# A graph layer's edge sum beside a Mamba branch: scan units in pairs, and the boundary moved from group 18 to group 24

## The diff under test

`fill` and `see` each work on both channel halves of one state in one instruction of twice the width, with the row of B or C broadcast over the halves, and the semaphores count pairs. The boundary between the two parts moves from 18 to 24 groups: 192 columns beside the sequence part, 224 beside the 224 units, and six more groups in which VectorE weights 6 of 8 columns. The feeds that GpSimd could have made (for no half: the tuple was empty) are taken out.

```diff
-            pe.wait_ge(self.seens, i + 1)
+            pe.wait_ge(self.seens, i // KT + 1)
...
-            v.wait_ge(self.feeds[m], i // KT + 1)
+            v.wait_ge(self.feeds, i // KT + 1)
             if i >= self.DEEP:
-                v.wait_ge(self.seens, i - self.DEEP + 1)
+                v.wait_ge(self.seens, (i - self.DEEP) // KT + 1)
...
+        pair = lambda a, n, W: a[:, n * KT % self.DEEP:n * KT % self.DEEP + KT, 0:W]
+        both = lambda n, which, W: self.rows[:, n % self.SLOTS, which:which + 1, 0:W].to_broadcast([P, KT, W])
...
-            v.tensor_tensor(self.feed[:, i % self.DEEP, 0:W], self.U[:, self.slot(c), m, 0:W], self.rows[:, n % self.SLOTS, 0, 0:W], ALU.mult).then_inc(self.feeds[m], 1)
...
-            v.tensor_tensor(self.seen[:, i % self.DEEP, 0:W], self.state[:, i % self.DEEP, 0:W], self.rows[:, n % self.SLOTS, 1, 0:W], ALU.mult).then_inc(self.seens, 1)
+            if n >= 2:
+                v.wait_ge(self.scans, (n - 1) * KT)
+            v.tensor_tensor(pair(self.feed, n, W), self.U[:, self.slot(c), :, 0:W], both(n, 0, W), ALU.mult).then_inc(self.feeds, 1)
+
+        def see(n):
+            W = self.cols(self.units[n * KT][0])
+            v.wait_ge(self.scans, (n + 1) * KT)
+            v.wait_ge(self.c_in[n % self.SLOTS], 16 * (n // self.SLOTS + 1))
+            if n >= 2:
+                v.wait_ge(self.sums, (n - 1) * KT)
+            v.tensor_tensor(pair(self.seen, n, W), pair(self.state, n, W), both(n, 1, W), ALU.mult).then_inc(self.seens, 1)
...
         fill(0)
-        fill(1)
         scan(0)
         for i, (c, s, m) in enumerate(self.units):
-            if i + 2 < len(self.units):
-                fill(i + 2)
-            if i + 1 < len(self.units):
+            if m == 0:
+                if i // KT + 1 < SPANS * STATES:
+                    fill(i // KT + 1)
                 scan(i + 1)
-            if c and s == 0 and m == 0:
-                finish(c - 1)
-            see(i)
+            else:
+                if i + 1 < len(self.units):
+                    scan(i + 1)
+                if c and s == 0:
+                    finish(c - 1)
+                see(i // KT)
             yield
...
-    RING, FIRST = 4, 18
+    RING, FIRST = 4, 24
```

More of the change, by code:

```diff
@@ L987 @@
     SLOTS, DEEP = 4, 4
-    POOL_FEEDS = ()
     SMALL = 1.0 / 64
@@ L1022, in __init__ @@
          self.omade, self.oout) = (sem(n) for n in names)
-        self.feeds = [sem(f"feeds{m}") for m in range(KT)]
+        self.feeds = sem("feeds")
         self.units = [(c, s, m) for c in range(SPANS) for s in range(STATES) for m in range(KT)]
@@ L1042, in load_bc @@
         if n >= self.SLOTS:
-            for m in range(KT):
-                sp.wait_ge(self.feeds[m], n - self.SLOTS + 1)
+            sp.wait_ge(self.feeds, n - self.SLOTS + 1)
         sp.dma_start(self.rows[:, n % self.SLOTS, 0, 0:self.cols(c)], self.D["bc"][s, at].partition_broadcast(P)).then_inc(self.b_in[n % self.SLOTS], 16)
         if n >= self.SLOTS:
-            sp.wait_ge(self.seens, (n - self.SLOTS + 1) * KT)
+            sp.wait_ge(self.seens, n - self.SLOTS + 1)
         sp.dma_start(self.rows[:, n % self.SLOTS, 1, 0:self.cols(c)], self.D["bc"][s + STATES, at].partition_broadcast(P)).then_inc(self.c_in[n % self.SLOTS], 16)
@@ L1293, in gpsimd @@
         for i, (c, s, m) in enumerate(self.units):
[L1294 to L1301, removed]
             yield
@@ L1368, in scan, with fill @@
             v.tensor_tensor_scan(self.state[:, i % self.DEEP, 0:W], self.decay[m][:, 0:W], self.feed[:, i % self.DEEP, 0:W], start, ALU.mult, ALU.add).then_inc(self.scans, 1)
[L1370 to L1374, removed]
+        pair = lambda a, n, W: a[:, n * KT % self.DEEP:n * KT % self.DEEP + KT, 0:W]
+        both = lambda n, which, W: self.rows[:, n % self.SLOTS, which:which + 1, 0:W].to_broadcast([P, KT, W])
+        def fill(n):
+            c, s, _ = self.units[n * KT]
+            W = self.cols(c)
             if s == 0:
@@ L1377, in fill @@
             v.wait_ge(self.b_in[n % self.SLOTS], 16 * (n // self.SLOTS + 1))
-            if i >= self.DEEP:
-                v.wait_ge(self.scans, i - self.DEEP + 1)
-            v.tensor_tensor(self.feed[:, i % self.DEEP, 0:W], self.U[:, self.slot(c), m, 0:W], self.rows[:, n % self.SLOTS, 0, 0:W], ALU.mult).then_inc(self.feeds[m], 1)
[L1382 to L1389, removed]
-            v.tensor_tensor(self.seen[:, i % self.DEEP, 0:W], self.state[:, i % self.DEEP, 0:W], self.rows[:, n % self.SLOTS, 1, 0:W], ALU.mult).then_inc(self.seens, 1)
+            if n >= 2:
[8 more added lines that the diff above has]
+            v.tensor_tensor(pair(self.seen, n, W), pair(self.state, n, W), both(n, 1, W), ALU.mult).then_inc(self.seens, 1)
         def finish(c):
```

## The program it belongs to

```python
h = jax.nn.leaky_relu(s_src[src] + s_tgt[tgt], 0.2)          # per edge and head
attn = exp(h - max) / segment_sum(exp(h - max), tgt)
agg = jax.ops.segment_sum(proj[src] * attn[:, :, None], tgt)
...
dA = jnp.exp(dt[:, :, None] * A)                              # 3125 x 256 x 16
dBx = (dt * xc)[:, :, None] * Bm[:, None, :]
def step(h, t):
    dA_t, dBx_t, C_t = t
    h = dA_t * h + dBx_t
    return (h, h @ C_t)
_, y = lax.scan(step, zeros, (dA, dBx, Cm))
```

## Where the time went without the edit

| | us |
|---|---|
| median of 3 runs | 3074.37 |
| range of the runs | 3071.85 to 3075.65 |
| the profiled execution | 3072.17 |
| its span | 3070.1 |
| VectorE busy | 1942.2 (63%) |
| GpSimd busy | 1083.1 (35%) |
| ScalarE busy | 1341.0 (44%) |
| TensorE matmul busy | 1673.7 (55%) |

### Its profile

The page is one execution under the profiler, slowest core; times in us unless marked ns, Lnnn a source line. Parts: engine busy times, 40 slices in busy tenths (PEclk is TensorE's granted clock), DMA queues, the critical chain, the costliest instruction groups (busy, mean ns, idle before and its releaser), DMA issues. The chain is left out here.

```text
span 3070.1 us, 26571 instructions
## 1 busy us (share of the span) xinstructions
PE 1673.7 (55%) x5719; PEld 928.0 (30%) x5719; DVE 1942.2 (63%) x4079; ACT 1341.0 (44%) x4254; POOL 1083.1 (35%) x1056
## 2 busy tenths in 40 slices
PE   4200000012978536644666666651169379999998
PEld 4200000011666412221122222230035245555556
DVE  7978677768653338787999999977533531111112
ACT  3079888852210224444666666651245122222223
POOL 1767777732000567674444444413300000000000
PEclk9555555556987768865556666656589689999999
DMA  4256766631000656566766776542600200000000
GB/s 122 61 186 232 241 215 213 221 135 41 0 15 2 192 160 203 197 206 238 223 199 214 229 228 204 186 138 79 214 21 0 87 1 7 7 1 7 7 7 8
DMA packets 175985, 379.89 MB, mean 124 GB/s; under 512 B 36102, under 2 KB 94117, under 8 KB 162406
## 3 DMA queue, kind: packets, MB, share of 16 engines
q1 hardware_dynamic: 129446, 252.51, 24.0%
q0 software_dynamic: 46400, 125.94, 14.4%
HBM read 224.11 MB, written 154.24 MB: 123 GB/s over the span
## 5 line engine op out<-in xcount | busy, mean ns | idle before, releaser
L551 POOL DMA_INDIRECT later_got<-table_d,src_idx x416 | 478.9, 1151 | 402.7 <-ACT later_bank L572 253.6
L1191 PE MATMUL later_bank<-later_arena,ident 128*128 128x512 f32 (+1 forms) x448 | 366.1, 918 | 219.3 <-DVE later_arena L1390 219.1
L551 POOL DMA_INDIRECT first_got<-table_d,src_idx x416 | 403.0, 969 | 186.6 <-issue 121.8
L572 ACT ACTIVATE first_bank<-first_got,first_weight 128x65 f32<-128x65 f32 x1648 | 401.8, 299 | 74.1 <-DVE first_run L649 73.8
L2330 DVE SCALAR_TENSOR_TENSOR X<-experts_y_ps,experts_share,X 128x256 f32 (+1 forms) x200 | 83.5, 477 | 392.8 <-PE experts_y_ps L2242 392.8
L572 ACT ACTIVATE later_bank<-later_got,later_weight 128x65 f32<-128x65 f32 x1216 | 306.3, 299 | 1.9 <-DVE later_run L649 1.9
L2279 ACT ACTIVATE experts_h<-experts_p,experts_shift,experts_scale 128x512 f32<-128x512 f32 (+1 forms) x224 | 151.9, 728 | 354.9 <-PE experts_p L2225 233.8
L2203 POOL COPY experts_xt<-HLT 128x512 f32 (+2 forms) x14 | 7.5, 568 | 736.8 <-DVEq L2336 463.2
L1191 PEld LDWEIGHTS later_bank<-later_arena,ident 128*128 128x128 f32 x448 | 104.2, 283 | 462.1 <-DVE later_arena L1390 452.9
L1262 ACT ACTIVATE later_bank<-later_DT,later_a 128x512 f32<-128x512 f32 (+1 forms) x224 | 144.3, 644 | 226.3 <-DVE later_arena L1368 219.8
L1368 DVE TENSOR_TENSOR_SCAN later_arena<-later_bank,later_end,later_arena 128x512 f32<-128x512 f32 (+1 forms) x192 | 219.0, 1141 | 0.2 <-issue 0.2
(11 more groups left out here) (428 smaller groups left out, 3240.3 us busy)
## 6 DMA issues: line engine op xcount, KB each, us to landing
sums_d<-first_run SPq DMA_DIRECT2D x52, 1056.0 KB, 4.4
sums_d<-later_run SPq DMA_DIRECT2D x52, 1056.0 KB, 5.3
later_rows<-bc_d SPq DMA_DIRECT2D x192, 256.0 KB, 5.2
first_got<-table_d,src_idx POOLq DMA_INDIRECT x416, 3.0
later_got<-table_d,src_idx POOLq DMA_INDIRECT x416, 5.0
expert_w<-in_L_ffn_W SPq DMA_DIRECT2D x2, 2048.0 KB
table_d<-first_out_rows SPq DMA_DIRECT2D x25, 132.0 KB, 1.7
table_d<-begin_out_rows SPq DMA_DIRECT2D x25, 132.0 KB, 1.9
```

The costliest lines, as they stand in the source:

```text
L551: pool.indirect_dma_start(self.got[:, slot, u, :], None, self.D["table"], bass.IndirectOffsetOnAxis(self.C["src_idx"][:, col:col + 1], 0)) ...
L572: ins = act.activation(self.lanes[n % self.LANES][:, cells], self.got[:, g % self.RING, u, cells], ACT.Copy, scale=self.weight[:, g % 2, h ...
L1191: pe.matmul(self.y_ps[m][:, 0:W], C["ident"][:], self.seen[:, i % self.DEEP, 0:W], start=False, stop=s == STATES - 1).then_inc(self.sums, 1)
```

## Timing with the edit

About level: a run takes 0.41% less time than it did.

The changed kernel takes 3061.14 us (median of 5 runs, 3058.24 to 3064.85), the kernel before beside it 3074.37 us (3071.50 to 3075.65). The ratio is 0.9959 with a 95% interval of 0.9944 to 0.9973: 13.2 us, 0.4% faster.

The account below looks back on a forecast made before the run. VectorE was taken to bound the long part, with no engine full in the short one. Pairs -16, leaving columns -25 and coming columns +40 gave -1 us, the last span perhaps 2 more: 3071 us, range 3050 to 3091.

Parts of the forecast that it names:

- The bound: Long part, with the scan units: VectorE sets the time, busy 49.69 of 50 us; in the short part no engine is full.
- The pairs: Long part: one double-width instruction replaces two, about 70 ns net for each of 224 pairs, -16 us.
- The columns that leave: Long part: 48 columns fewer, each saving a 471 ns add and about 170 ns of rescaling and maximum search, -25 us.
- the last span: Last span, bound by ScalarE's weighting: gives perhaps 2 us more.
- The columns that come: Short part: six more groups add 48 us of VectorE work, less 8 us given back, +40 us.
- 8 us a group: Short part, VectorE: 2.08 us for weighting six columns, eight adds of about 0.5, 2 us for the rest.
- 8 us given back from waits: Short part: the sequence part has as many steps on more columns, so idle time was let give back 8 us.
- The gathers: Short part, GpSimd: 200 columns at 1.49 us plus 20 us other work end at 1423 us, ahead of VectorE's 1447.
- The feared slower outcome: Short part: added columns cost 1.98 us each, 95 instead of 40 us, 3126 us; chance of over 0.2% slower 0.32.

## Review

### Why the prediction was right, and where a term was off

**The cause of the gain.** The forecast was 3071 us, in effect no change, in a range of 3050 to 3091, with a chance of 0.40 for a gain above 0.2%. Measured were 3061 us, a gain of 0.4%. Shown by the runs: the merge of two VectorE multiplies into one is the whole of it. With the pairs alone the kernel had the ratio 0.9959 to the kernel before, that of the full change; with the boundary alone it had 1.0007 (0.9998 to 1.0016); with the pairs' order and signals kept and each pair issued as two instructions the gain was gone (1.0016, 1.0007 to 1.0026).

The stage has two parts: a short one, in which the edge columns run beside the branch's sequence part (convolution, projections, softplus), and a long one, in which they run beside the scan units. A column is one gather of 128 rows, and eight columns are a group.

**The bound.** The prediction took VectorE as what bounds the long part. Right: it was busy in 631.9 of 641.0 us before and in 590.7 of 597.8 after.

**The pairs, forecast -16 us.** The mechanism was right, the size a little off: with the pairs alone the long part lost 12.9 us, 58 ns for each of 223 saved instructions. The prediction's own figures, 137 ns by the records less 77 of overlap, give 60 ns and 13 us; it took "about 70". The records of a pair save 2 x 681 - 1214 = 148 ns for the multiply by B and 2 x 663 - 1197 = 129 for the one by C. But a record starts before the one ahead of it ends: in the long part before, the records add up to 721.8 us in a busy time of 631.9, 76 ns for each of 1177. Each instruction that is saved takes one such overlap with it. VectorE's busy time fell by 14.7 us, 66 ns a merge, and its idle time grew by 1.8. The Trainium skill, "Vector Engine (DVE) Microarchitecture Reference", section 5.2, states about 75 ns for an instruction after queue overlap. By it 224 merges would give an estimated 17 us; the trace has 58 ns, and 63 ns where the pairs as one instruction are compared with the same pairs split (14.2 us).

**The columns that leave, forecast -25 us, and 2 for the last span.** Measured with the boundary alone: -30.2 us. VectorE's busy time fell by 26.3 us, near the forecast, and its idle time by 3.9. The two forecasts for the long part together, -43 us, met the measured -43.2 only because the two errors, some 3 us each, cancel; that is luck.

**The columns that come, forecast +40 us.** This is the step that failed, and it is most of the 10 us between forecast and result. Measured: +31.0 us, and +31.4 with the boundary alone. The forecast had 48 us of VectorE work, at 8 us a group, less 8 us given back from waits, for which it gave no reason beyond the steps of the sequence part being as many as before. Both terms were off, in opposite directions. VectorE was busy only 22.5 us more (217.9 to 240.5), not 48, and it was idle 8.5 us more, not 8 less. So the sum missed by 9 us only because an error of 25.5 and one of 16.5 partly cancel, which is luck too.

The work was less than 48 us for three reasons, and they add up. First, the 8 us a group was read from means that hold something else. In the kernel before, the weighting of six columns has a mean of 2014 ns, but a median of 1776: two records of 3.9 us pull the mean up. They lie where GpSimd multiplies a tile of its own. In the short part before, 14 VectorE records were over 100 ns longer than the median of their group; all 14 lie beside GpSimd's arithmetic, and together they are 17.1 us too long. By undisturbed records a group costs 0.43 for the rescaling, 1.78 for the weighting, 8 x 0.48 for the adds and 1.2 for scores and maxima, 7.25 us, or 43.5 for six groups. Timeline of the kernel before at one disturbed place (start, us, engine):

```profile
1306.64 4.17 DVE L649 SCALAR_TENSOR_TENSOR later_run<-later_run,same_prev,later_own 128x260 f32<-128x260 f32 x3
1306.74 1.30 POOL L1284 TENSOR_SCALAR later_arena<-later_arena 128x1024 f32<-128x1024 f32 x1 [10.83 <-ACT later_arena L1219]
1308.12 2.41 POOL L1286 TENSOR_TENSOR later_arena<-later_arena 128x1024 f32<-128x1024 f32 x1
```

Three adds take 4.17 us here, and 1.53 elsewhere; the last ends 0.28 us after the GpSimd multiply does. Second, after the change the same GpSimd work mostly falls where VectorE waits for gathers anyway:

```profile
1249.80 0.47 DVE L649 SCALAR_TENSOR_TENSOR later_run<-later_scaled,same_prev,later_bank 128x260 f32<-128x260 f32 x1
1250.86 2.34 POOL L1284 TENSOR_TENSOR later_arena<-later_arena 128x1024 f32<-128x1024 f32 x1
1253.01 0.27 DVE L601 TENSOR_TENSOR later_score<-later_got,ed 128x32 f32<-128x32 f32 x1 [2.74 <-DMA later_got<-table_d,src_idx]
```

GpSimd's arithmetic in this part takes 24.5 us before and after. VectorE was busy in 24.2 of them before and in 7.8 after, and the excess of its long records fell from 17.1 to 3.1 us: 14 us that the old columns gave back. Third, the new instructions overlap like the others: the overlap of records grew by 6.5 us (21.9 to 28.4), which the forecast took off in the long part and not here. 43.5 - 14.0 - 6.5 = 23.0 us, against the measured 22.5. That the held instructions vanish because VectorE now waits for gathers at those times was read from the traces and not tried by a run of its own.

**The gathers.** The forecast let GpSimd finish the 200 gathers of the short part at 1423 us, in time. In the changed kernel it issued the 200th at 1402.6 and the 213th at 1420.0, and then stood from 1421.0 to 1432.0 us, waiting for the branch. So they were in time, and earlier than forecast. Not foreseen was that VectorE would wait for them before that: 60.7 us in place of 29.0. This is what made its idle time grow. With 24 us of GpSimd's arithmetic moved to VectorE the wait was 39.3 us, but the short part only 4.9 us shorter than in the changed kernel, while VectorE's busy time rose from 240.5 to 250.3. That speaks for the gathers as one limit and VectorE's load as another; no run separates them further.

**The feared slower outcome**, added columns at the old pace of 1.98 us, 95 us in all, did not come: the waits for the sequence part did not grow with the groups. VectorE's wait for ScalarE's weighted columns fell from 22.3 to 0.4 us, and GpSimd's wait for the exponential from 23.4 us to none. The 15 us wait for a store, once, at the end of this part, stayed (16.9).

### What to carry to other kernels

Where an engine is busy without a gap, fusing two of its instructions is worth the difference of the records less the overlap of neighbours, here 58 to 63 ns on VectorE, and not the difference alone, here 129 to 148; the overlap can be taken from the trace before the change, as the sum of the records less the busy time. Moving work to a part with idle time gains only if that idle time takes it in: here it took in nothing, the idle time grew, and 48 columns cost 31 us where they came and saved 30 where they left, so look up both prices, with the same overlap taken off each. Take the price of an instruction from the median of its records and look at the largest one, since a mean over a stretch in which another engine holds it up charges that stretch's trouble to every new copy.

### What the runs showed of the hardware that had not been expected

Arithmetic of GpSimd on tiles in on-chip memory (SBUF) holds up a VectorE instruction with two inputs there until it ends. In the kernel before, each of the six that ran into GpSimd's 2.4 us multiply of 1024 elements took about 2 us more (1.88 to 2.16) whatever its own size: 3.93 us for a weighting of 1560 elements that otherwise takes 1.78, and 2.34 us for a subtraction of 36 elements that otherwise takes 0.19. From the kernel before:

```profile
1267.19 2.58 POOL L1286 TENSOR_TENSOR later_arena<-later_arena 128x1024 f32<-128x1024 f32 x1
1267.49 2.34 DVE L610 TENSOR_TENSOR later_less<-later_score,later_top 128x36 f32<-128x36 f32 x1
```

The Trainium skill, "SBUF — State Buffer", section "SBUF: two separate sides", states this as an exclusive lock: whichever of a GpSimd operation and a VectorE operation with two inputs there starts first keeps the port pair, and "the other fully blocks". The trace agrees, in the other order too: after the change, a GpSimd multiply by a constant that came while VectorE's weighting was running took 2.05 us, and 1.05 where none ran.

The second was that TensorE's granted clock in the long part rose with the pairs: 0.61 before, 0.70 with the pairs at either boundary, 0.69 with the split pairs, 0.64 with the boundary alone. So most of it goes with the new order, and not with the merge. In that order TensorE waits for VectorE's multiply by C once for two matmuls. Its waits in the long part, before and then after (us in total, times, longest):

```profile
PE later_bank L1191 <- DVE later_arena L1390: 219.1, 191, 9.6
```

```profile
PE later_bank L1189 <- DVE later_arena L1379: 244.1, 101, 12.6
```

TensorE's busy time fell from 417 to 359 us with the pairs alone, and from 403 to 357 with the split pairs against the boundary alone, where the part got no shorter.
